# Macaron transformer block on eight cores: the query projection in two blocks of eight key blocks, the value weights later in the DMA queue, and another program order

### What is the reference?

```python
def ffn(x):                       # mu_r, mu_k per channel; W_r, W_k, W_v 128x128
    x_prev = concat([zeros, x[:, :-1, :]], axis=1)
    xr = mu_r * x + (1.0 - mu_r) * x_prev
    xk = mu_k * x + (1.0 - mu_k) * x_prev
    r = sigmoid(xr @ W_r.T)
    return r * (square(relu(xk @ W_k.T)) @ W_v.T)

def attn(x):                      # w_q, w_k, w_v (16, 64, 128), w_o (1024, 128)
    q, k, v = (einsum('ntc,hdc->nhtd', x, w) for w in (w_q, w_k, w_v))
    a = einsum('nhtd,nhsd->nhts', q, k) / sqrt(64)
    a = softmax(where(causal_forbidden, -inf, a), axis=3)
    return einsum('nhts,nhsd->nthd', a, v).reshape(n, t, -1) @ w_o

x = x + 0.5 * ffn(layernorm(x))
x = x + attn(layernorm(x))
x = x + 0.5 * ffn(layernorm(x))
```

### What does the change do?

The queries of blocks 0 to 7 are projected in one run of eight blocks in place of two of four. A matmul is then 136 columns wide in place of 68, three heads fill a bank in place of seven, and the number of Q steps stays 12 (6 and 6 in place of 3, 3 and 6). The table is sent ahead of the last two parts of the slab, and the value and output weights are sent only behind two "own" steps, which wait for the first feed-forward of blocks 0 to 7. All five step lists have another order.

```diff
-Q_BLOCKS = [(0, 4), (4, 8), (8, 16)]
+Q_BLOCKS = [(0, 8), (8, 16)]
...
     "pe": """
-        warm warm T1 K R T1 V K R V T1 G warm G T2 warm T1 K R T2 V Q Q Q Q piece piece Q piece piece Q
-        piece T2 piece K piece R piece piece V row row piece piece M scores scores piece piece M piece
...
+        warm warm T1 K warm R T1 V T1 K R V T1 R K G G T2 V R T2 K Q Q Q Q Q Q warm piece piece T2 piece
+        piece V row piece piece M scores piece piece M row piece scores piece T2 piece av piece scores
...
     "act": """
-        wmix xT scale relu xT scale tanh relu tanh xT scale G G T2 xT relu tanh T2 Q Q Q Q Q Q values T2
-        relu values tanh row row M exp M exp exp T2 row exp z Q exp Q Q exp Q exp exp Q Q exp z row exp
...
+        wmix xT relu scale scale xT tanh xT scale relu tanh xT tanh relu G G T2 tanh T2 relu Q Q Q Q Q Q
+        values T2 values row M M row exp T2 exp Q exp Q Q exp z row exp Q Q exp exp Q values z exp exp
...
     "dve": """
-        stats.a scale.a stats.a stats.a shift stats.a shift shift valid update stats.b update stats.b
-        scale.b mix masks scale.b low mix update low stats.b Q Q Q scale.b piece Q piece piece Q piece Q
...
+        stats.a scale.a stats.a stats.a masks shift stats.a shift shift valid update stats.b mix update
+        stats.b scale.b mix scale.b update stats.b low low Q Q Q Q scale.b Q Q piece piece piece piece
...
     "pool": """
-        masks rstd.a rstd.a rstd.a rstd.a less less less rstd.b diff unit rstd.b diff unit rstd.b values
...
+        masks rstd.a rstd.a rstd.a rstd.a less diff less rstd.b diff rstd.b unit unit rstd.b less values
...
     "sp": """
-        slab mus wf slab slab slab tab wqk wvo row row own own row own own row row row row row out out
+        slab wf mus slab tab slab slab wqk own own wvo row row row own own row row row row row out out
```

More of the change, by code:

```diff
@@ L136 @@
     "pe": """
-        warm warm T1 K R T1 V K R V T1 G warm G T2 warm T1 K R T2 V Q Q Q Q piece piece Q piece piece Q
-        piece T2 piece K piece R piece piece V row row piece piece M scores scores piece piece M piece
-        scores piece scores piece scores T2 av scores row piece av Q piece Q av piece Q piece scores Q
-        piece scores piece av Q piece Q scores piece av piece scores av piece scores piece av row piece
-        scores piece av piece av av piece piece scores scores piece av piece piece scores scores piece
@@ L142 @@
[L142 to L151, removed]
@@ L152 @@
-        scores scores oproj oproj scores scores scores av oproj oproj scores av oproj av oproj scores av
-        av oproj oproj scores av scores scores scores oproj av oproj av scores av av oproj scores scores
-        av av av oproj av av av oproj oproj oproj oproj T1 R K warm T1 warm K V R V
+        warm warm T1 K warm R T1 V T1 K R V T1 R K G G T2 V R T2 K Q Q Q Q Q Q warm piece piece T2 piece
+        piece V row piece piece M scores piece piece M row piece scores piece T2 piece av piece scores
@@ new lines @@
+        piece Q piece scores piece Q piece Q scores piece av row scores Q av piece piece Q av piece
+        scores piece av Q piece av scores scores piece scores piece scores piece av scores row av piece
+        av piece av piece piece scores scores piece piece av piece scores piece scores piece piece av
+        scores piece scores piece av piece scores piece av piece av row scores piece piece av av av
+        scores piece piece av scores piece piece scores scores piece av piece scores piece av av scores
@@ new lines @@
+        row piece av oproj piece av oproj piece piece scores scores piece scores scores piece av scores
+        piece av piece av scores av piece piece av scores piece av scores piece piece scores av scores
+        row piece scores piece av piece av scores piece piece scores av piece av av piece piece scores
+        scores av row scores piece piece av oproj av scores scores scores piece piece av av scores av
+        scores piece av av piece piece scores av scores av scores scores piece av av av scores scores
@@ new lines @@
+        piece piece av scores av piece scores scores av scores scores av av piece av scores scores
+        scores piece av scores av av piece av piece scores scores scores av scores piece av av av scores
+        av scores av scores scores row av scores av av scores av scores av av scores scores av av scores
+        av scores scores oproj oproj av av av scores scores oproj scores oproj av av oproj av scores
+        oproj oproj scores scores scores oproj oproj scores av oproj oproj av scores scores av scores av
@@ L155 @@
+        av scores av av av av av oproj oproj oproj oproj T1 K warm R V T1 warm K R V
     """,
     "act": """
-        wmix xT scale relu xT scale tanh relu tanh xT scale G G T2 xT relu tanh T2 Q Q Q Q Q Q values T2
-        relu values tanh row row M exp M exp exp T2 row exp z Q exp Q Q exp Q exp exp Q Q exp z row exp
-        exp exp exp exp exp z exp exp row exp exp exp exp exp exp z exp exp exp row exp values exp exp
-        exp exp exp exp values z exp exp exp exp exp exp row exp row exp exp exp exp z exp exp exp exp
@@ L161 @@
-        exp exp exp exp exp exp exp exp exp exp exp exp exp exp exp exp exp exp exp exp exp exp row exp
-        exp exp z exp exp exp z exp exp exp exp exp exp exp exp exp exp exp exp exp exp z xT tanh relu
+        wmix xT relu scale scale xT tanh xT scale relu tanh xT tanh relu G G T2 tanh T2 relu Q Q Q Q Q Q
+        values T2 values row M M row exp T2 exp Q exp Q Q exp z row exp Q Q exp exp Q values z exp exp
+        exp row exp exp exp exp exp z exp exp exp row exp exp exp exp z exp exp exp values row exp exp
@@ L163 @@
+        exp exp exp exp exp exp z exp row exp exp exp exp exp row exp exp exp exp exp z exp exp exp exp
+        exp exp exp exp exp exp exp exp exp exp exp exp exp exp exp exp exp exp exp exp exp row exp exp
+        exp exp exp exp z z exp exp exp exp exp exp exp exp exp exp exp exp exp exp exp z xT tanh relu
         xT relu tanh
@@ L165 @@
     "dve": """
-        stats.a scale.a stats.a stats.a shift stats.a shift shift valid update stats.b update stats.b
-        scale.b mix masks scale.b low mix update low stats.b Q Q Q scale.b piece Q piece piece Q piece Q
-        piece low piece piece neg piece piece neg update piece piece stats.b edge piece piece edge piece
-        scale.b piece low_p piece low_p neg low low_p edge piece piece Q low_p piece Q edge Q piece
-        low_p piece Q piece piece Q Q low_p piece low_p piece neg piece piece edge low_p piece low_p
@@ L171 @@
[L171 to L180, removed]
@@ L181 @@
-        low_p oproj oproj low_p low_p oproj oproj low_p low_p oproj oproj low_p oproj low_p low_p edge
-        oproj edge stats.a low_p edge low_p edge low_p low_p oproj low_p oproj scale.a oproj oproj oproj
-        oproj stats.a scale.a update update
+        stats.a scale.a stats.a stats.a masks shift stats.a shift shift valid update stats.b mix update
+        stats.b scale.b mix scale.b update stats.b low low Q Q Q Q scale.b Q Q piece piece piece piece
+        low neg update piece piece stats.b piece piece neg edge scale.b piece piece low_p piece low edge
@@ new lines @@
+        piece piece piece Q piece piece Q neg low_p Q low_p edge piece low_p piece Q piece edge low_p
+        piece low_p Q piece low_p piece piece Q piece edge neg low_p piece low_p edge low_p piece piece
+        piece piece low_p piece piece low_p piece piece low_p piece piece low_p piece low_p piece piece
+        neg low_p piece piece low_p edge piece low_p low_p piece masks edge piece piece low_p low_p
+        piece piece piece piece low_p neg piece low_p low_p piece piece low_p piece piece piece piece
@@ new lines @@
+        edge neg low_p edge low_p low_p piece low_p piece low_p low_p piece piece low_p piece piece
+        low_p piece piece low_p piece piece low_p piece piece low_p low_p piece low_p piece piece neg
+        oproj low_p edge piece piece edge low_p low_p edge low_p low_p edge piece oproj low_p piece
+        piece low_p edge piece low_p piece low_p edge edge low_p low_p low_p piece piece low_p edge
+        piece low_p edge low_p low_p edge low_p low_p piece low_p edge piece edge low_p piece low_p
@@ L184 @@
+        low_p edge low_p low_p low_p piece edge piece piece low_p edge low_p low_p neg edge low_p edge
+        low_p edge low_p edge low_p low_p edge low_p edge low_p edge oproj low_p low_p z oproj low_p
+        low_p low_p oproj oproj low_p oproj low_p oproj oproj low_p oproj low_p oproj oproj low_p
+        stats.a oproj low_p edge low_p low_p oproj edge low_p edge low_p edge low_p low_p scale.a oproj
+        oproj oproj oproj stats.a scale.a update update
     """,
     "pool": """
-        masks rstd.a rstd.a rstd.a rstd.a less less less rstd.b diff unit rstd.b diff unit rstd.b values
@@ L187 @@
-        values rstd.b low_p low_p low_p low_p low_p low_p low_p low_p low_p low_p low_p low_p low_p
```

(8 more changed lines are left out.)

### What does the profiler show before the change?

How to read it: one execution, slowest core, us unless ns; L and a number is a source line. 1 busy time by engine, 2 the same in 40 slices (tenths; PEclk the granted TensorE clock), 3 DMA queues, 4 the chain that set the end, 5 groups by cost and what they waited for, 6 DMA issues and landing times.

```text
span 198.8 us, 3947 instructions; the slowest of 8 cores (196.2 to 198.8 us)
## 1 busy us (share of the span) xinstructions
PE 187.0 (94%) x1051; PEld 149.3 (75%) x1051; DVE 156.8 (79%) x479; ACT 121.6 (61%) x290; POOL 82.4 (41%) x141
## 2 busy tenths in 40 slices
PE   7699589998999999999999999999999999999964
PEld 2277369956888788878887878888889987768932
DVE  1646978999999999999999766785569587759962
ACT  3376754473888477567777565877746755536332
POOL 6368940232523144234474434465455333416310
PEclk9999969999999999999999999999999999999999
DMA  4892000000000000000000000000000000000000
GB/s 132 132 302 107 5 0 2 5 0 0 0 10 9 0 12 5 0 2 5 0 0 0 0 4 0 2 2 3 0 0 3 0 0 2 5 0 0 3 0 26
DMA packets 2208, 3.88 MB, mean 20 GB/s; under 512 B 734, under 2 KB 1420, under 8 KB 1932
## 3 DMA queue, kind: packets, MB, share of 16 engines
q1 hardware_dynamic: 2188, 3.63, 6.9%
HBM read 3.35 MB, written 0.13 MB: 17 GB/s over the span
## 4 chain that ended last, share of the span: by engine, by line
PE 83%; DVE 9%; issue 4%; DMA 2%; POOL 1%; ACT 1%; POOLq 0%; DVEq 0%
PE ps L584 9%; PE ps L610 9%; PE ps L611 9%; PE ps L612 9%; PE ps L631 8%; PE ps L632 7%; PE ps L635 7%; PE ps L572 5%; PE ps L649 4%; PE ps L526 3%; PE ps L531 3%; PE ps L538 2%; PE ps L562 2%; DMA xk<-x_slab 2%; PE ps L506 1%
## 5 line engine op out<-in xcount | busy, mean ns | idle before, releaser
L1024 POOL TENSOR_TENSOR p_parts<-prob,p_parts 128x192 fp32r<-128x192 f32 (+16 forms) x90 | 52.8, 591 | 78.2 <-ACT p_parts L757 78.2
L756 ACT ACTIVATE prob<-ps 128x512 f32<-128x512 f32 (+16 forms) x90 | 46.5, 517 | 38.7 <-issue 12.5
L883 DVE TENSOR_REDUCE most<-ps 128x1 f32<-128x512 f32 (+3 forms) x86 | 51.6, 612 | 3.9 <-PE ps L584 2.5
L757 ACT ACTIVATE p_parts<-ps 128x512 fp32r<-128x512 f32 (+16 forms) x90 | 46.5, 517 | 0.0
L913 DVE TENSOR_TENSOR p_parts<-prob,p_parts 128x320 fp32r<-128x320 f32 (+16 forms) x90 | 40.1, 457 | 8.0 <-ACT p_parts L757 7.6
L631 PE MATMUL ps<-p_parts,vh 128*128 128x512 f32 (+1 forms) x74 | 29.5, 399 | 0.0
L610 PE MATMUL ps<-qh,xh 128*128 128x512 f32 (+1 forms) x74 | 29.3, 397 | 0.0
L632 PE MATMUL ps<-p_parts,vl 128*128 128x512 f32 (+1 forms) x74 | 28.1, 379 | 0.0
L635 PE MATMUL ps<-p_parts,vh 128*128 128x512 f32 (+1 forms) x74 | 27.9, 377 | 0.0
L611 PE MATMUL ps<-qh,xl 128*128 128x512 f32 (+1 forms) x74 | 27.9, 377 | 0.0
L612 PE MATMUL ps<-ql,xh 128*128 128x512 f32 (+1 forms) x74 | 27.9, 377 | 0.0
(11 more groups left out here) (135 smaller groups left out, 309.6 us busy)
## 6 DMA issues: line engine op xcount, KB each, us to landing
xk<-x_slab SPq DMA_DIRECT2D x4, 256.0 KB, 4.1
wqk<-w_qk SPq DMA_DIRECT2D x1, 1024.0 KB, 11.4
wvo<-w_vo SPq DMA_DIRECT2D x1, 1024.0 KB, 13.4
xo<-xk SPq DMA_DIRECT2D x16, 8.0 KB
wf<-w_ffn SPq DMA_DIRECT2D x1, 192.0 KB, 3.8
y<-xo SPq DMA_DIRECT2D x2, 64.0 KB, 1.6
qh<-mrow SPq DMA_DIRECT2D x7, 2.0 KB
xe<-xk SPq DMA_DIRECT2D x4, 2.0 KB
```

The costliest lines, as they stand in the source:

```text
L756: act.activation(prob[whole], bank, ACT.Exp, scale=SCALE)
L757: act.activation(ph[tile], bank, ACT.Exp, scale=SCALE).then_inc(s_ex, 1)
L883: dve.tensor_reduce(most[:, m % 2, tile, part:part + 1], ps[:, mx_bank((step, n)), 0:keys], AX.X, ALU.max).then_inc(s_rd, 1)
L1024: pool.tensor_tensor(pl[tile], prob[whole], ph[tile].bitcast(F32), ALU.subtract).then_inc(s_pp, 1)
```

### How long did it take before?

| what | value |
|---|---|
| time, median of 2 runs | 216.51 us (215.97 to 217.04) |
| the profiled execution's own time | 200.55 us |
| its span on the slowest core | 198.8 us (cores: 196.2 to 198.8) |
| PE busy | 187.0 us (94%), 1051 matmuls |
| DVE busy | 156.8 us (79%) |
| ACT busy | 121.6 us (61%) |
| POOL busy | 82.4 us (41%) |
| PE on the chain that ended last | 83% of the span |
| granted TensorE clock | 1.000 on five cores, 0.990 or 0.991 on three |

### Faster or slower?

The edit cost 0.9% of the run time.

The changed kernel takes 1.009 times the time of the kernel before, 95% interval 1.0068 to 1.0113: 0.9% slower. The changed kernel's median is 202.28 us (200.90 to 203.27, 36 runs). The profiled execution of the changed kernel took 201.05 us, with a span of 198.6 us on its slowest core (196.9 to 198.6), beside 200.55 and 198.8 before.

A forecast was written before the change was run, and what follows sets the result against it. The prediction took TensorE to bound the kernel. Its terms, 3.5 + 1.5 + 0.5 = 5.5 us of a 198.8 us span, made 2.8%, taken as 2.4% for new waits: from 216.51 to 211.3 us, range 208.3 to 215.5.

The forecast's parts named there:

- TensorE is full from 80 us on, so what is saved before moves the end: TensorE, 80 to 120 us: busy all 40.00 us, so a matmul saved anywhere ahead should move the end.
- provided the inputs keep pace: Condition on matmuls saved ahead of 80 us: they move the end only if their input chain keeps pace.
- Half as many projection matmuls save 3.5 us: Query projections of the first eight blocks: 64 instructions become 32, at 0.11 us each 3.5 us off TensorE.
- The copies out of PSUM stay twelve steps, so nothing changes there: Projection copies out of PSUM: they stay twelve steps, so ScalarE and VectorE gain little.
- 0.4% off its sum for such waits: All six projections must be copied out before the first maximum: 2.8% is taken as 2.4% for new waits.
- The new order gives 1.5 us by filling the hole of 2.89 us ahead of the first key transpose: TensorE's 2.89 us idle: weight subtraction goes behind three roots, feed-forward of blocks 8 to 15 fills in; 1.5 us gained.
- The half clock behind the hole returns 0.5 us: After the gap, 27 to 32 us, clock 0.72 on one core: part of 1.4 us may return, counted as 0.5.
- The prediction's other way: TensorE, 30 to 50 us: late folding and six copies (about 0.8 us each on VectorE) starve it; end at 218 us.

### Why was the prediction wrong?

The prediction was 211.3 us from 216.51, 2.4% faster; measured was 0.9% slower, 202.28 us against about 200.5. The main cause of the missing gain: about half of the projection work saved on TensorE came back as waits of TensorE in the same stretch, 32 to 50 us, where its input comes through VectorE and ScalarE, and the new order, which was to remove a wait, added about as much idle time again. On a core at full clock in both kernels TensorE's busy time there fell by 2.90 us, its idle time rose by 2.90 us (1.17 to 4.07), and the span was 196.9 us in both. With the old query blocks put back into the changed kernel the idle time was 2.48 us. So the new order and queue account for 1.3 us of the new idle time and the wide block for 1.6. At the end of the kernel the wide block gained 1.5 us and order and queue lost 1.4, and the two cancel.

Point by point:

- **TensorE is full from 80 us on, so what is saved before moves the end.** The fact held: 40.00 of 40.00 us. The step built on it was where the prediction failed. A full engine later on says that its start matters; it doesn't say that less work before the start brings the start forward. That is set by the waits of the stretch in which the work was saved, and the prediction gave the condition (provided the inputs keep pace) without reading it. In the kernel before VectorE was busy 17.21 of 18.00 us there.
- **Half as many projection matmuls save 3.5 us.** On TensorE this was right: 7.56 us became 4.21, 3.35 less. At the end it was worth 1.5 us: with the old, narrow blocks in the new order, full-clock cores took 193.9 to 194.0 us from VectorE's first statistics (the landing of the first data) to the end, and with the wide block 192.4 to 192.5. In the old order the wide block left TensorE waiting 2.29 us for VectorE's low copies ahead of the fifth projection, and the clock went to half behind it on all four traced cores that had kept it until then. No such core ended before 199.7 us, where most of the kernel before took 196 to 198. What the block would be worth there at full clock stays open.
- **The copies out of PSUM stay twelve steps, so nothing changes there.** Their number stayed, but six of them must now be done ahead of the first piece (the first product from which maxima are taken), in place of three. The first piece started 3.05 us later, but 1.94 of them because the projections themselves began later in the new order. With the low copies of the first six steps taken away the waits ahead of the fifth projection and of the first piece fell by 1.0 us and the end came 0.7 to 1.1 us earlier. The prediction took 0.4% off its sum for such waits, 0.8 us, and the wide block lost about 1.8 of its 3.35 on the way to the end. One such copy takes about 0.6 us on VectorE, not 0.8.
- **The new order gives 1.5 us by filling the hole of 2.89 us ahead of the first key transpose.** New order and queue with the old blocks cost 1.4 us against the kernel before: 193.9 to 194.0 against 192.1 to 193.0, mean 192.5. The hole was 2.47 to 2.89 us on three cores and 0.97 to 1.14 on the other five, and the new order has waits of 0.67, 0.69 and 0.72 us in its place: on a core at full clock TensorE was idle for 1.14 us from 20 to 32 us before and 1.46 after. Behind the projections the order places the transposition of the maxima, the row and the scores so early that TensorE stands 0.73, 0.50 and 0.77 us before them, with the wide block and with the old ones alike. Putting pieces back among the projections gave back 0.4 us. The other 1.0 belongs to further moves of order or queue; that it is these three waits (2.0 us together, where the kernel before had one of 0.57) is read from the timeline and wasn't tried by a run.
- **The half clock behind the hole returns 0.5 us.** Before, two of eight cores had a clock of 0.72 from 27 to 32 us, and one of them was the slowest. After, all 16 traced cores had 1.00 there, so this loss did go. It didn't bring the end forward, since in both kernels other cores fall to half clock at the first feed-forward product, where four instructions take 3.65 us in place of 1.96, and one of these is then the slowest.
- **Overlooked: the weights of the feed-forward, 192 KB, now stand directly behind the first slab.** The first statistics start at 4.43 to 6.44 us in place of 4.07 to 4.82, and the core that started latest ended last, at 200.3 us. With the two loads behind the slab swapped back alone, the kernel took 201.51 us in place of 202.28, and its slowest core stayed below 200 us in all six executions, where that of the changed kernel reached 200.0 or more in 23 of 37. This is the part of the timed loss that a run shows, 0.8 of about 1.8 us. For the rest there is no shown cause: full-clock cores of the two kernels end alike. A second fall of the clock near 41 to 44 us, behind the new waits, was seen on two cores when the low copies were left out, and stays a candidate.

The prediction's other way, that late folding and the six copies starve TensorE from 30 to 50 us by more than the terms give back, named the right stretch and, in the copies, the right mechanism for about 1 us of it. Of the folding the trace shows one wait of 0.72 us, for ScalarE's copies of the folded matrices. The size was wrong: the starving took back the terms, and the end moved by 0.9%, not to 218 us.

### What carries over to other kernels?

Work taken off the engine that bounds the kernel is worth nothing by itself in a stretch where that engine already waits for another's copies: read who releases it there, and count only what that wait's chain gets shorter. A wider block halves the instructions and makes everything behind it wait for the whole block; price the later start of the first consumer beside the saving. Here, with the old order, the first piece started 3.46 us later, part of it at half clock, for a saving of 3.35. And where every core must have its data before the slowest can end, try a small load between the first one and a large one: here that was worth about 0.8 us.

### What did the runs show of the hardware?

An fp32 matmul instruction of 136 columns cost little more on TensorE than one of 68: 46 of 68 columns in 5.25 us, 0.114 each, and 24 of 136 columns in 3.02 us, 0.126 each.

In two-microsecond windows the granted clock rested at 1.00 (2.4 GHz) or fell to 0.50 (1.2 GHz). It fell to half at 9.9 to 10.3 us on some cores, after TensorE had stood 1.04 or 1.27 us and again 0.78 us, while another core that had stood 1.18 and 0.78 us kept it; and it was at half from about 35 to 45 us where TensorE had been busy 0.59 of 2.00 us. With the wide block in the old order it also stood at 0.81, on four cores from 20 to 140 us, but for some us around 41 at 0.50. The Trainium skill, page "TensorE: Matmul & The Clock Gate", section "Part 1: The HAM clock gate", states that the array's clock is gated to 1.2 GHz when it has been idle and to 2.4 GHz when busy; the traces agree with 1.00 and 0.50 as levels, at which the same four instructions took 1.96 us and 3.65.

The first load landed later with 192 KB queued directly behind it than with 1 KB there, as VectorE's first statistics show: the mean of eight cores was 4.67 to 5.04 us in six traces against 4.28 to 4.57 in three, and the latest core 5.05 to 6.44 against 4.63 to 5.06. The Trainium skill, page "DMA: Bandwidth & Descriptors", section "Queues, rings and completion order", states that each DMA engine takes descriptors in ring order but that a later one may finish its write before an earlier one. No run here looked at single engines, so none shows that.
